# A vision tower on eight cores: the skip term added in PSUM, the gate on VectorE, two-operand conversions and a new instruction order

## The chip, the cores and the metric

The kernel runs as one program on the 8 cores of one Trainium2 chip. Each core works on an eighth of the batch (8 of 64 images) with its own copy of the weights; the cores don't exchange anything. The metric is device time in microseconds of the slowest core, median over runs. A core has TensorE (PE in the profile), VectorE (DVE), ScalarE (ACT), GpSimd (POOL) and SyncE (SP), which issues most of the loads. Each engine takes its own instructions in order and waits on semaphores for the others. TensorE writes to PSUM, eight banks of 2 KB per partition; the other data lie in SBUF.

## What is computed

Two blocks on 196 tokens of 192 channels per image. The part of the reference that the change touches is the second block's mixer and feed-forward:

```python
h = tok(x)                                     # patches (768) -> 192
h = h + attn0(layernorm(h))                    # linear attention with decay, state from image 0
h = h + ffn0(layernorm(h))                     # 192 -> 768 -> 192, gelu
# second block: selective state space mixer, I = 384 channels, N = 16 states
hidden, gate = split(in_proj(layernorm(h)))
u  = silu(conv4(hidden) + conv_b)
ts, Bm, Cm = split(u @ x_proj.T)
dt = softplus(ts @ dt_proj.T + dt_proj_b)
state = exp(A * dt) * state + dt * Bm * u      # scan over the 196 tokens
y  = sum_n(state_n * C_n)
y  = (y + u * D) * silu(gate)                  # the skip term D u and the gate
h  = h + y @ out_proj.T
# second feed-forward, activations and weights quantized
xq = clip(round(x_norm * scale), -128, 127)    # then matmul, silu(gate) * up, again quantized, matmul
```

## The kernel before

**Tiling.** A core's 8 images are two groups g of GB = 4. Activations stand with 4 images x 28 tokens = 112 on the partitions, 7 such tiles j per group, taken in PAIRS p = 0..3 (2, 2, 2 and 1 tile). The state space mixer works with 128 channels on the partitions (c = 0..2) and tokens on the free axis, in four stages s: s = 0 and 2 are the first 112 tokens of group 0 and 1, s = 1 and 3 the last 84. So an operand has 448 or 336 columns. A stage has 48 units i (3 channel blocks x 16 states), 192 in all.

**A unit.** ScalarE writes exp(A dt) to one of three PSUM banks (`exp`, L1067); VectorE, or for 4 states of 16 GpSimd (`pdbu`, L1526), writes dt B u (`dbu`, L1328) to a slot `st` in SBUF; VectorE scans in place (`scan`, L1340); GpSimd multiplies by C (`cmul`, L1537); TensorE adds up the 16 products, transposed, in PSUM (`ssum`, L819). After 16 units ScalarE copies the sum to SBUF (`yt`, L1082), TensorE turns it back into a side bank (`yback`, L830), VectorE adds D u (`ysum`, L1346, writing over u in `hh`), and GpSimd multiplies by silu(gate), which ScalarE left in `yg` (`gated`, L1544). In odd stages `glast` (L1549) scales the last token. Then TensorE does the output projection (`op`, L841). The causal convolution is a sum of four products with diagonal matrices `cdiag` (L783, L786), built by ScalarE from the identity `ident` (L1004).

**The last part** (`back` steps) runs per pair: norm, `round4` on ScalarE, the conversion to bf16 `qx` on VectorE (L1410: subtract a constant, minimum with 127), transposes with the bf16 identity `identb` (`qt`, L858), `fi` (L866), `sgl`, `y2` (L1420), `gain5` (GpSimd, L1564), `peak5`, `step5` (L1395), `rcp5`, `round5`, the conversion `q2` (L1442), transposes (`q2t`, L876), `out` (L886), `o`, `store`.

**The start.** Image 0's tokens are embedded first (`x0tok`, L595), normalized in small steps on VectorE and GpSimd, transposed (`x0tr`, L602) and copied by ScalarE (`x0turn`, L908). Keys, values and gates of image 0 (`k0`, `v0`, `gate`, L618) follow, then per head `a` and `b` (L629) with masks, and transposes of rows of tables (`trab` 0 to 13, L639 and L640, copied by `arow` and `brow`). Ordinary images are embedded by `tok` (L678). Apart from that, the decay rates are made: `ratepick` (L661) is a transpose on TensorE that waits for three loads, the last of them `in_gather_c`; `ratediag` (VectorE, L1210), `rategather` (TensorE, L668) and `rate0` (ScalarE, L933, L935) follow. The quantizer's weight sums are `qsum` (ScalarE, L941, L944). SyncE issues the loads in one queue in program order, ScalarE issues thirteen small ones before its first instruction.

**The order.** The program is written as streams of steps (`setup_steps`, `front_steps`, `scan_steps` and so on), and the table `AT` (L199) gives each step one number. `schedule` sorts all steps by these numbers, and each engine issues its own steps in that order. So the table fixes what stands behind what on every engine, and, by `Plan`, which PSUM bank a step gets.

## Time and profile before

| | |
|---|---|
| median of three runs | 469.65 us (469.56 to 469.97) |
| the profiled execution | 470.97 us |
| span of its slowest core, core 4 | 469.2 us |
| spans of all cores | 462.0 to 469.2 us |
| PE busy, share of the span | 402.2 us, 86% |
| DVE | 370.1 us, 79% |
| ACT | 333.7 us, 71% |
| POOL | 313.1 us, 67% |

The profile is of one execution, on the slowest core. Matmuls are pipelined and their ends are modelled, so a busy TensorE isn't TensorE at its peak. Neighbouring instructions of an engine overlap a little in the records, so that sums of durations are some per cent above the time they take up. Shares over the whole span say little here, since the kernel has parts with different limits; busy time by stretch says more.

### The profile page before, as it was taken

Reading aid. Unit: us, or ns where it says so; the run is one execution under the profiler, and the core shown is the slowest. Engines: PE = TensorE matmul, PEld = TensorE weight load, DVE = VectorE, ACT = ScalarE, POOL = GpSimd, SP = SyncE. Lnnn points to the kernel's source line nnn. Section 1 sums busy time; section 2 is a strip of 40 time slices with the busy share of each in tenths; the row PEclk is TensorE's granted clock in tenths of the full one; section 3 lists DMA queues with packets and bytes.
Section 4 is the critical chain, followed back from the end, with each engine's and each line's share of the span. In section 5 each row is a group of like instructions: output and inputs, shape, how many; then the busy total and the mean of one; then the engine's idle time right before and its main releaser. Section 6 shows DMA issues by size and latency. Waiting matters only on the chain. (4 is left out here: it accounts for less than half of the span.)

```text
span 469.2 us, 7869 instructions; the slowest of 8 cores (462.0 to 469.2 us)
## 1 busy us (share of the span) xinstructions
PE 402.2 (86%) x2379; PEld 332.2 (71%) x2379; DVE 370.1 (79%) x719; ACT 333.7 (71%) x779; POOL 313.1 (67%) x427
## 2 busy tenths in 40 slices
PE   7029999999999999999999989999975976567675
PEld 6019899996789888899866669877744844354545
DVE  0012463443767999999999999999999999999996
ACT  0102345324599879998988997899985888979775
POOL 0000001201157899999999997999997999989962
PEclk9758999999999999999999997999986797658956
DMA  7894010202199000288000696000049500000003
GB/s 220 226 216 109 1 32 0 60 0 60 55 267 294 30 1 0 90 190 196 3 1 2 203 243 188 2 0 1 1 115 222 138 2 0 1 1 1 2 15 88
DMA packets 18267, 38.44 MB, mean 82 GB/s; under 512 B 3649, under 2 KB 13537, under 8 KB 18130
## 3 DMA queue, kind: packets, MB, share of 16 engines
q1 hardware_dynamic: 16498, 37.73, 30.7%
q10 hardware_dynamic: 1728, 0.21, 0.4%
q8 instruction: 19, 0.31, 0.3%
q14 instruction: 22, 0.18, 0.1%
HBM read 36.53 MB, written 1.40 MB: 81 GB/s over the span
## 5 line engine op out<-in xcount | busy, mean ns | idle before, releaser
L1537 POOL TENSOR_TENSOR ssm_mem<-ssm_mem 128x448 f32<-128x448 f32 (+1 forms) x192 | 177.6, 953 | 10.4 <-DVE ssm_mem L1340 9.3
L1340 DVE TENSOR_TENSOR_SCAN ssm_mem<-bank,ssm_mem 128x452 f32<-128x452 f32 (+1 forms) x192 | 176.8, 962 | 5.5 <-ACT bank L1067 3.0
L819 PE MATMUL bank<-ident,ssm_mem 128*112 128x128 f32 (+1 forms) x672 | 106.9, 299 | 14.1 <-POOL ssm_mem L1537 11.0
L1067 ACT ACTIVATE bank<-ssm_mem,amat 128x448 f32<-128x448 f32 (+1 forms) x192 | 107.5, 579 | 7.8 <-DVE ssm_mem L1340 7.0
L819 PEld LDWEIGHTS bank<-ident,ssm_mem 128*112 128x112 f32 (+1 forms) x672 | 83.2, 147 | 36.5 <-POOL ssm_mem L1537 20.1
L1328 DVE TENSOR_TENSOR ssm_mem<-bank,ssm_mem 128x448 f32<-128x448 f32 (+1 forms) x144 | 75.1, 549 | 2.9 <-ACT ssm_mem L1039 1.8
L1526 POOL TENSOR_TENSOR ssm_mem<-ssm_mem 128x448 f32<-128x448 f32 (+1 forms) x48 | 48.9, 1021 | 6.1 <-PE bank L819 6.1
L728 PE MATMUL bank<-xT,wfi 96*128 96x224 f32 (+1 forms) x192 | 35.3, 336 | 0.2
L1067 ACT ACT_TABLE_LOAD x24 | 30.8, 1283 | 4.9 <-DVE bank L1317 4.5
L1483 POOL TENSOR_TENSOR small<-small,nhalf 112x2 f32<-112x2 f32 x6 | 4.2, 693 | 44.9 <-DVE small L1261 44.9
L728 PEld LDWEIGHTS bank<-xT,wfi 96*128 96x128 f32 x192 | 32.6, 192 | 0.9 <-DVE ssm_mem L1346 0.5
L678 PE MATMUL bank<-wtok,front_mem 128*112 128x192 f32 x168 | 31.4, 340 | 0.0
L1496 POOL TENSOR_TENSOR h<-h,xln 112x384 f32<-112x384 f32 (+1 forms) x8 | 7.2, 899 | 35.1 <-DVE xln L1294 35.1
L678 PEld LDWEIGHTS bank<-wtok,front_mem 128*112 128x112 f32 x168 | 28.4, 185 | 1.6 <-issue 1.3
L738 PE MATMUL bank<-wfo,front_mem 128*112 128x192 f32 x168 | 29.1, 328 | 0.2 <-ACT front_mem L984 0.2
L738 PEld LDWEIGHTS bank<-wfo,front_mem 128*112 128x112 f32 x168 | 27.2, 178 | 0.5 <-ACT front_mem L984 0.4
L1210 DVE TENSOR_TENSOR ssm_mem<-bank,ssm_mem 128x768 f32<-128x768 f32 x1 | 1.0, 957 | 30.1 <-PE bank L661 30.1
L1088 ACT ACTIVATE ssm_mem<-ssm_mem 128x4 f32<-128x4 f32 x96 | 17.5, 199 | 7.7 <-DVE ssm_mem L1340 7.4
L1471 POOL TENSOR_TENSOR ssm_mem<-ssm_mem,nhalf 98x2 f32<-98x2 f32 x1 | 0.7, 713 | 33.3 <-DVE ssm_mem L1163 33.3
L866 PE MATMUL bank<-qwi,front_mem 96*112 96x512 bf16 x56 | 19.7, 490 | 2.2 <-DVE small_b L1395 1.3
L961 ACT ACTIVATE xT<-bank 96x448 f32<-96x448 f32 (+1 forms) x24 | 11.5, 487 | 11.0 <-PE bank L580 10.9
L750 PE MATMUL bank<-xT,winp 96*128 96x448 f32 (+1 forms) x48 | 17.5, 497 | 1.6 <-ACT ssm_mem L1053 1.0
(177 smaller groups left out, 801.4 us busy)
## 6 DMA issues: line engine op xcount, KB each, us to landing
ssm_mem<-rows_scratch SPq DMA_DIRECT2D x15, 896.0 KB, 13.0
ssm_mem<-rows_scratch SPq DMA_DIRECT2D x16, 672.0 KB, 7.3
front_mem<-in_xt SPq DMA_DIRECT2D x6, 672.0 KB, 6.9
out_tiles<-h SPq DMA_DIRECT2D x6, 168.0 KB, 2.1
ssm_mem<-in_q_in SPq DMA_DIRECT2D x1, 768.0 KB, 16.2
front_mem<-in_xt SPq DMA_DIRECT2D x2, 336.0 KB, 9.8
ssm_mem<-in_x0t SPq DMA_DIRECT2D x2, 294.0 KB, 4.8
wtok<-in_w_tok SPq DMA_DIRECT2D x2, 288.0 KB, 5.9
```

What stands on the lines that cost most here:

```text
L678: mm = pe.matmul(ps(name, g, p)[0:TT, (j - a) * D:(j - a + 1) * D], xst[:, 2 * (p % 2) + j - a, k, :], wtok[:, k, :], start=k == 0, stop=k ...
L728: mm = pe.matmul(ps(name, g, p, k)[:, m * w:(m + 1) * w], wfi[0:kk, e, hc * 128:(hc + 1) * 128], xT[0:kk, e, a * TT:b * TT], start=e == 0, ...
L738: mm = pe.matmul(ps(name, g, p)[0:TT, (j - a) * D:(j - a + 1) * D], gT[:, hc, (j - a) * TT:(j - a + 1) * TT], wfo[:, hc, :], start=hc == 0 ...
L750: mm = pe.matmul(ps(name, s, c)[:, 0:width(s)], winp[:, e, I + c * 128:I + (c + 1) * 128], xT[0:DH, e, a * TT:b * TT], start=e == 0, stop= ...
L819: mm = pe.matmul(bank[0:rows, YBANK, q * 128:(q + 1) * 128], st[:, i % STBUF, at:at + rows], ident[:], start=n == q == 0, stop=n == N - 1 ...
L866: mm = pe.matmul(ps(name, g, j, half)[0:TT, :], qT[:, e, j * TT:(j + 1) * TT], qwi[:, e, half * FH:(half + 1) * FH], start=e == 0, stop=e ...
L1067: act.activation(carried(ps(name, i), s)[:, :, 1:], images(dt[:, c, :], s), ACT.Exp, scale=amat[:, c, n:n + 1]).then_inc(sems[name], 1)
L1088: act.activation(carry[:, i % UNITS, :], carried(st[:, i % STBUF, :], s)[:, :, LEN[0]], ACT.Copy).then_inc(sems[name], 1)
L1328: dve.tensor_tensor(carried(st[:, i % STBUF, :], s)[:, :, 1:], images(bank[:, UBANK, :], s), images(bc[:, 0, n, :], s), ALU.mult).then_inc ...
L1340: dve.tensor_tensor_scan(st[:, i % STBUF, 0:n], bank[:, i % RATES, 0:n], st[:, i % STBUF, 0:n], 0.0, ALU.mult, ALU.add).then_inc(sems[name ...
L1526: pool.tensor_tensor(carried(st[:, i % STBUF, :], s)[:, :, 1:], images(us, s), images(bc[:, 0, n, :], s), ALU.mult).then_inc(sems[name], 1)
L1537: pool.tensor_tensor(part, part, images(bc[:, 1, n, :], s), ALU.mult).then_inc(sems[name], 1)
```

## The change

It does six things.

- The skip term: `cdiag` gets a fifth diagonal matrix per channel block, D times identity, made by ScalarE with the other four. `yback` becomes one PSUM accumulation: the transposes back, and behind them a matmul of that diagonal with u. An fp32 product like this is two matmuls in the trace. `ysum` is gone.
- The gate: `gated` moves from GpSimd to VectorE. It reads the sum from PSUM and silu(gate) from SBUF and writes `yg`. `tap` and `raw`, which overwrite `hh`, now wait for `yback` in place of `gated`.
- Six of eight `qx` conversions and two of eight `q2` conversions take a second operand: a column `most` that holds 127, repeated along the row, in place of the constant 127.
- `identb` is no longer loaded: it is read as the upper halves of the fp32 identity, every second bf16 element. One load less.
- Small constants move into `wsc`; `hh` is split by parity of the stage (a matter of space).
- Every number of the table `AT` is new.

```diff
-    return steps + [("yt", s, c), ("yback", s, c)] * (s in TURNED) + [("ysum", s, c), ("gated", s, c)] + [("glast", s, c)] * (s % 2)
+    return steps + [("yt", s, c), ("yback", s, c), ("gated", s, c)] + [("glast", s, c)] * (s % 2)
...
+ONE_PORT = dict(qx=[(0, 0), (0, 1), (0, 2), (0, 3), (1, 0), (1, 1)], q2=[(0, 0), (0, 1)])
...
-    quant=[4, 5, 6, 10, 150, 151, 152, 153, 169, 181, 189, 203, 204, 252, 253, 261],
+    quant=[95, 122, 147, 148, 116, 117, 183, 194, 195, 198, 199, 212, 229, 230, 231, 232],
...
-        ident, identb = sb("ident", [128, 128]), sb("identb", [128, 128], BF16)
+        ident = sb("ident", [128, 128])
+        identb = ident[:].bitcast(BF16).rearrange("p (c k) -> p c k", k=2)[:, :, 1]
...
# TensorE, yback
                     pe.wait_ge(*done("yt", s, c))
+                    pe.wait_ge(*done("silu", s, c))
+                    if s == 0:
+                        pe.wait_ge(*done("cdiag", c))
                     for q, (at, rows) in enumerate(y_blocks(s)):
-                        mm = pe.transpose(ps(name, s, c)[:, at:at + rows], yT[0:rows, q * 128:(q + 1) * 128], ident[0:rows, 0:rows])
-                    mm.then_inc(sems[name], 1)
+                        new = rows - (s % 2 and q < 2)
+                        pe.matmul(ps(name, s, c)[:, at:at + new], yT[0:new, q * 128:(q + 1) * 128], ident[0:new, 0:new],
+                                  start=q == 0, stop=False, is_transpose=True)
+                    pe.matmul(carried(ps(name, s, c), s)[:, :, 1:], cdiag[:, c, K, :], images(hh[s % 2][:, c, :], s), start=False, stop=True).then_inc(sems[name], 1)
...
# ScalarE, cdiag
-                    for m in range(K):
-                        ins = act.activation(cdiag[:, c, m, :], ident[:], ACT.Copy, scale=cw[:, c, m:m + 1])
+                    for m in range(K + 1):
+                        ins = act.activation(cdiag[:, c, m, :], ident[:], ACT.Copy, scale=cw[:, c, m:m + 1] if m < K else cvec[:, 2, c:c + 1])
...
# VectorE
+            def integers(name, g, p, to, of):
+                if (g, p) in ONE_PORT[name]:
+                    return dve.scalar_tensor_tensor(to, of, MAGIC, most.unsqueeze(1).to_broadcast(list(of.shape)), ALU.subtract, ALU.min)
+                return dve.tensor_scalar(to, of, MAGIC, 127.0, ALU.subtract, ALU.min)
...
-                elif name == "ysum":
-                    dve.wait_ge(*(done("yback", s, c) if s in TURNED else done("ssum", last_unit(s, c))))
-                    dve.scalar_tensor_tensor(part, part, cvec[:, 2, c:c + 1], total, ALU.mult, ALU.add).then_inc(sems[name], 1)
+                elif name == "gated":
+                    dve.wait_ge(*done("yback", s, c))
+                    dve.wait_ge(*done("sg", s, c))
+                    dve.tensor_tensor(columns, total, columns, ALU.mult).then_inc(sems[name], 1)
...
-                    dve.tensor_scalar(qx[:, a:b], xb[:, a:b], MAGIC, 127.0, ALU.subtract, ALU.min).then_inc(sems[name], 1)
+                    integers(name, g, p, qx[:, a:b], xb[:, a:b]).then_inc(sems[name], 1)
...
# GpSimd
-                elif name == "gated":
-                    pool.tensor_tensor(columns, hh[:, s % 2, c, 0:width(s)].rearrange("p (b j t) -> p b j t", b=GB, t=TC), columns, ALU.mult).then_inc(sems[name], 1)
```

What the new numbers do at the places that matter below is seen in the engines' own orders. (Line numbers of the changed kernel are three higher in the first half.)

TensorE from its start, before the change. L588 is the warm-up, L595 the embedding of image 0, L661 ratepick, L668 rategather, L678 tok, L602 x0tr, L618 keys, values and gates, L629 the tables a and b:

```order
L588 MATMUL bank<-ssm_mem 128x128 x8
L595 MATMUL bank<-wtok,ssm_mem 98x192 x12
L661 MATMUL bank<-ident,ssm_mem 128x16
L668 MATMUL bank<-ssm_mem 32x48 x16
L678 MATMUL bank<-wtok,front_mem 112x192 x6
L602 MATMUL bank<-ident,ssm_mem 96x98 x4
L678 MATMUL bank<-wtok,front_mem 112x192 x6
L618 MATMUL bank<-ssm_mem 128x196 x24
```

The same place in the changed kernel (L598 for L595, L681 for L678, L605 for L602, L621 for L618, L632 for L629):

```order
L591 MATMUL bank<-ssm_mem 128x128 x8
L598 MATMUL bank<-wtok,ssm_mem 98x192 x12
L681 MATMUL bank<-wtok,front_mem 112x192 x6
L605 MATMUL bank<-ident,ssm_mem 96x98 x4
L681 MATMUL bank<-wtok,front_mem 112x192 x6
L621 MATMUL bank<-ssm_mem 128x196 x16
L632 MATMUL bank<-ssm_mem 96x196 x6
L621 MATMUL bank<-ssm_mem 128x196 x8
```

Ratepick and rategather have left this place. They now stand behind 16 of the table transposes (trab 0 to 7) and behind the first two attention outputs.

ScalarE from its last load, before the change. L933 and L935 are rate0, L908 x0turn, L916 the sigmoid of the gate:

```order
L900 DMA ssm_mem<-in_gather_c 128x128
L933 ACT_TABLE_LOAD
L933 ACTIVATE amat<-bank 128x48
L935 ACTIVATE amat<-amat 128x48
L908 ACTIVATE ssm_mem<-bank 96x392
L916 ACT_TABLE_LOAD
L916 ACTIVATE ssm_mem<-bank 128x392 x2
```

And in the changed kernel, with L913 for x0turn, L921 for the sigmoid:

```order
L905 DMA ssm_mem<-in_gather_c 128x128
L913 ACT_TABLE_LOAD
L913 ACTIVATE ssm_mem<-bank 96x392
L921 ACT_TABLE_LOAD
L921 ACTIVATE ssm_mem<-bank 128x392
```

Rate0 stood ahead of x0turn; now x0turn is ScalarE's first step, and rate0 comes behind all arow copies and the quantizer sums.

VectorE around its last scans, before the change. L1340 is the scan, L1346 ysum, L1410 qx, L1442 q2, L1395 step5:

```order
L1340 SCALAR_TENSOR_TENSOR ssm_mem<-bank,ssm_mem 128x340 x5
L1401 RECIPROCAL small_b<-small_b 112x2
L1420 SCALAR_TENSOR_TENSOR front_mem<-bank,small_b,front_mem 112x512 x2
L1346 SCALAR_TENSOR_TENSOR ssm_mem<-ssm_mem,cvec,bank 128x336
L1410 TENSOR_SCALAR front_mem<-front_mem 112x384
L1430 TENSOR_REDUCE small_b<-front_mem 112x1 x2
L1346 SCALAR_TENSOR_TENSOR ssm_mem<-ssm_mem,cvec,bank 128x336
L1442 TENSOR_SCALAR front_mem<-front_mem 112x1024
```

And in the changed kernel. L1351 is the scan, L1154 a conversion with a second operand, L1359 the gate:

```order
L1351 SCALAR_TENSOR_TENSOR ssm_mem<-bank,ssm_mem 128x340 x3
L1414 RECIPROCAL small_b<-small_b 112x2 x2
L1154 SCALAR_TENSOR_TENSOR front_mem<-front_mem,wsc 112x1024
L1433 SCALAR_TENSOR_TENSOR front_mem<-bank,small_b,front_mem 112x512
L1154 SCALAR_TENSOR_TENSOR front_mem<-front_mem,wsc 112x384 x2
L1443 TENSOR_REDUCE small_b<-front_mem 112x1 x2
L1359 TENSOR_TENSOR ssm_mem<-bank,ssm_mem 128x4x3x28
L1408 SCALAR_TENSOR_TENSOR small_b<-small_b 112x2
L1359 TENSOR_TENSOR ssm_mem<-bank,ssm_mem 128x4x3x28
```

One conversion more stands behind the last scan (two qx in place of one, q2 of pair (0,0) ahead of them), and the gates stand where ysum stood.

## Rows read from the trace of the kernel before

**Rows 1.** Spans by core: span, mean granted TensorE clock.

```profile
core 4: 469.2 us, clock 0.899
```

**Rows 2.** Busy us by stretch: PE, PEld, DVE, ACT, POOL; PEclk, DMA share, GB/s.

```profile
12.70:31.60 18.90, 0.04 (x1) 0.00 (x0) 0.00 (x0) 1.28 (x1) 0.00 (x0) 0.63 0.98 227
...
40.70:126.60 85.90, 85.89 (x559) 78.28 (x557) 40.68 (x116) 36.57 (x90) 8.56 (x18) 1.00 0.10 30
...
135.40:214.60 79.20, 78.10 (x511) 69.39 (x510) 75.24 (x113) 71.10 (x171) 71.88 (x81) 0.99 0.42 111
214.60:428.00 213.40, 182.45 (x995) 139.74 (x994) 209.22 (x373) 186.05 (x447) 199.91 (x258) 0.89 0.27 71
```

**Rows 3.** TensorE in order of time: start, us, instruction, idle before and its releaser.

```profile
6.68 6.06 PE L595 MATMUL bank<-wtok,ssm_mem 128*98 128x192 f32 x24 [0.89 <-DMA wtok<-in_w_tok]
31.66 0.28 PE L661 MATMUL bank<-ident,ssm_mem 16*128 16x16 f32 x1 [18.91 <-DMA ssm_mem<-in_gather_c]
33.09 1.85 PE L668 MATMUL bank<-ssm_mem 128*32 128x48 f32 x32 [1.15 <-DVE ssm_mem L1210]
...
38.40 0.50 PE L602 MATMUL bank<-ident,ssm_mem 98*96 98x98 f32 x4
38.74 2.13 PE L678 MATMUL bank<-wtok,front_mem 128*112 128x192 f32 x12
40.70 0.50 PE L618 MATMUL bank<-ssm_mem 96*128 96x196 f32 x2
```

**Rows 4.** ScalarE in order of time, its last load issue to x0turn.

```profile
16.58 0.49 ACTq L900 DMA_DIRECT2D ssm_mem<-in_gather_c  x1
17.10 1.28 ACT L933 ACT_TABLE_LOAD   x1 [17.10 <-issue]
...
38.94 0.49 ACT L908 ACTIVATE ssm_mem<-bank 96x392 f32<-96x392 f32 x1 [3.47 <-PE bank L602]
```

**Rows 5.** Loads: count, KB each, median us from issue to landing.

```profile
ssm_mem<-in_w_outt SPq DMA_DIRECT2D x1, 384.0 KB, 12.4
...
wop<-in_w_op SPq DMA_DIRECT2D x1, 288.0 KB, 13.5
...
ssm_mem<-in_gather_c ACTq DMA_DIRECT2D x1, 64.0 KB, 15.0
```

**Rows 6.** SyncE in order of time: the issue of two of these loads.

```profile
7.03 0.68 SPq L514 DMA_DIRECT2D ssm_mem<-in_w_outt  x1
...
25.74 0.53 SPq L514 DMA_DIRECT2D wop<-in_w_op  x1
```

**Rows 7.** Groups by line and shape: busy us, mean ns of one, idle before.

```profile
L1328 DVE TENSOR_TENSOR ssm_mem<-bank,ssm_mem 128x448 f32<-128x448 f32 x72 | 41.7, 606 | 2.8 <-ACT ssm_mem L1039 1.8 <-PE bank L819 0.6
...
L1544 POOL TENSOR_TENSOR ssm_mem<-ssm_mem 128x448 f32<-128x448 f32 x6 | 6.9, 1147 | 0.0
...
L1346 DVE SCALAR_TENSOR_TENSOR ssm_mem<-ssm_mem,cvec,bank 128x448 f32<-128x448 f32 x6 | 4.0, 660 | 0.0
...
L1294 DVE SCALAR_TENSOR_TENSOR xln<-bank,decp,xln 112x384 f32<-112x384 f32 x6 | 3.6, 606 | 2.7 <-PE bank L714 2.7
```

**Rows 8.** VectorE in order of time: two conversions and two small maxima.

```profile
355.00 4.07 DVE L1410 TENSOR_SCALAR front_mem<-front_mem 112x384 bf16<-112x384 f32 x1
...
360.32 0.34 DVE L1410 TENSOR_SCALAR front_mem<-front_mem 112x384 bf16<-112x384 f32 x1
...
391.41 0.15 DVE L1395 SCALAR_TENSOR_TENSOR small_b<-bank,small_b 112x2 f32<-112x2 f32 x1
...
433.71 0.85 DVE L1395 SCALAR_TENSOR_TENSOR small_b<-small_b 112x2 f32<-112x2 f32 x1
```

**Rows 9.** GpSimd in order of time, beside the first and the last of these.

```profile
357.73 1.13 POOL L1544 TENSOR_TENSOR ssm_mem<-ssm_mem 128x448 f32<-128x448 f32 x1
...
432.34 2.20 POOL L1544 TENSOR_TENSOR ssm_mem<-ssm_mem 128x336 f32<-128x336 f32 x2
```

**Rows 10.** VectorE of core 1 in order of time, the same conversion.

```profile
355.50 0.81 DVE L1410 TENSOR_SCALAR front_mem<-front_mem 112x384 bf16<-112x384 f32 x1
```

More of the change, by code:

```diff
@@ L258 @@
     inp=["tap", "conv"], inpr=["raw"], cmm=["silu"], tsm=["ts"], dtp=["soft"], ginp=["sg"],
-    op=["h3"], yback=["ysum"], gps=["step4"], qt=["qturn"], q2t=["q2turn"], out=["o"], spread=["brow0"])
+    op=["h3"], yback=["gated"], gps=["step4"], qt=["qturn"], q2t=["q2turn"], out=["o"], spread=["brow0"])
 TILED = ("tok", "fo", "op")
@@ L298, in __init__ @@
                 if n == 0:
-                    use(("y", s, c), YBANK, [("yt" if s in TURNED else "ysum", s, c)])
+                    use(("y", s, c), YBANK, [("yt", s, c)])
             else:
@@ L411, in program @@
         cw, cvec = sb("cw", [128, IC, K]), sb("cvec", [128, 5, IC])
-        amat, cdiag = sb("amat", [128, IC, N]), sb("cdiag", [128, IC, K, 128])
+        amat, cdiag = sb("amat", [128, IC, N]), sb("cdiag", [128, IC, K + 1, 128])
         qwi, qwo = sb("qwi", [DH, 2, 2 * FH], BF16), sb("qwo", [128, FC, D], BF16)
@@ L415, in program @@
         wsc = sb("wsc", [128, 16])
-        nhalf, magic, eps = sb("nhalf", [TT, J]), sb("magic", [TT, 1]), sb("eps", [TT, 1])
+        nhalf = sb("nhalf", [TT, J])
+        magic, eps, decp, most = (wsc[0:TT, i:i + 1] for i in (11, 12, 13, 14))
         stats, stats_b = sb("stats", [TT, J, 6]), sb("stats_b", [TT, J, 6])
@@ L795, in _ @@
                         pe.wait_ge(*done("silu", s, c))
-                        mm = pe.matmul(ps(name, s)[0:PROWS, 0:width(s)], wxp[:, c, :], hh[:, s % 2, c, 0:width(s)], start=c == 0, stop=c == IC - 1)
+                        mm = pe.matmul(ps(name, s)[0:PROWS, 0:width(s)], wxp[:, c, :], hh[s % 2][:, c, 0:width(s)], start=c == 0, stop=c == IC - 1)
                     mm.then_inc(sems[name], 1)
@@ L816, in _ @@
                     pe.wait_ge(*done("cmul", i))
-                    if s in TURNED:
-                        for q, (at, rows) in enumerate(y_blocks(s)):
-                            mm = pe.matmul(bank[0:rows, YBANK, q * 128:(q + 1) * 128], st[:, i % STBUF, at:at + rows], ident[:],
-                                           start=n == q == 0, stop=n == N - 1 and q == len(y_blocks(s)) - 1, is_transpose=True)
-                        mm.then_inc(sems[name], 1)
-                        continue
-                    pe.matmul(images(bank[:, YBANK, :], s), ident[:], carried(st[:, i % STBUF, :], s)[:, :, 1:], start=n == 0, stop=n == N - 1).then_inc(sems[name], 1)
+                    for q, (at, rows) in enumerate(y_blocks(s)):
+                        mm = pe.matmul(bank[0:rows, YBANK, q * 128:(q + 1) * 128], st[:, i % STBUF, at:at + rows], ident[:],
+                                       start=n == q == 0, stop=n == N - 1 and q == len(y_blocks(s)) - 1, is_transpose=True)
+                    mm.then_inc(sems[name], 1)
                 elif name == "yback":
@@ L891, in _ @@
         def _(act):
-            for dst, src in ((mask[:], mask_c), (decp[:], decp_c)):
+            for dst, src in ((mask[:], mask_c), (decp, decp_c)):
                 act.dma_start(dst, src).then_inc(begun[2], 16)
@@ L1464, in _ @@
                 if name == "nhalf":
-                    pool.memset(magic[:], MAGIC)
-                    pool.memset(eps[:], LN_EPS)
+                    pool.memset(magic, MAGIC)
+                    pool.memset(eps, LN_EPS)
+                    pool.memset(most, 127.0)
                     pool.memset(nhalf[:], -0.5).then_inc(sems[name], 1)
```

139 lines of the change are left out of this document (67 added, 72 removed).

## The prediction

> **What bounds the kernel now.** I read four views, in this order. First the spans by core: the time is that of the slowest core, core 4, at 469.2 us, which is 1.8 under the 470.97 of its execution [rows 1]. The median of the unprofiled runs is 469.65, 1.3 below the profiled execution; I make the sum against 470.97 and take off 1.3 at the end.
>
> Then busy time by stretch, cut where the program changes its bound [rows 2]. From 12.7 to 31.6 us no engine computes; all they do is one table load. From 40.7 to 126.6, until the rate projection of stage 0, TensorE is busy for 85.89 of 85.90 us. In stage 0 of the scans (135.4 to 214.6) TensorE has 78.10 and VectorE 75.24 of 79.2. From there to the last scan (214.6 to 428.0) VectorE has 209.22 of 213.4, GpSimd 199.91, TensorE only 182.45. The 41 us after that are the feed-forward tail.
>
> Third, TensorE's instructions in order of time [rows 3]: it ends the first embedding at 12.74 and then stands for 18.91 us in front of L661 (ratepick), which waits for the load of in_gather_c. That load is issued last on ScalarE's queue, at 16.58, and lands 15.0 us later, at 31.6 [rows 4, 5]. The engine takes its instructions in order, so the image work behind L661 stands too. Only at 40.70 does the first matmul on attention weights (L618) start.
>
> Last, VectorE beside GpSimd around L1410, the conversion to bf16. On core 4 one conversion of 384 elements takes 4.07 us and a few us later the same one takes 0.34 [rows 8]. It started at 355.00 and ended at 359.07; GpSimd was at work until 357.73 + 1.13 = 358.86 [rows 9]. So it is held until GpSimd pauses.
>
> **The head.** The new order puts ratepick behind trab 0 to 7 and rategather behind the first attention outputs; ScalarE's rate0 goes behind the quantizer sums. The stall then is not in front of the image work. What is late next? Behind the x0 embedding stands the normalization, small steps on VectorE and GpSimd, then x0tr (L602). Before the change it began once ratediag was over, before 33.09, and x0tr began by 38.40 with 12 embedding matmuls at the lower clock in between: at most 5.3 us, so x0tr starts by 12.74 + 5.3 = 18.0 [rows 3]. ScalarE issues loads until 17.1 and then loads a table for 1.28, so x0turn (0.49, L908) ends at 17.10 + 1.28 + 0.49 = 18.9 [rows 4]. The value, gate and decay loads are ahead of in_w_outt in the same queue, and that lands at 7.03 + 12.4 = 19.4 [rows 5, 6]. So the first L618 matmul starts between 18.9 and 19.4 plus 0.7 for wgr, 20.1, instead of 40.70. I take 19.2: 21.5 us earlier. Behind it now come ratepick (0.28) and rategather (1.85) [rows 3], which stood in front of it; at most 2.1, less at the full clock: take 1.5. **The head gives −20.0** (−18.5 to −20.5). From there on TensorE works as densely as before, over the same steps. The later loads hide: in_gather_c at 31.6 is wanted near 40, and the quantizer loads (25.74 + 13.5 = 39.2 [rows 5, 6]) near 50, behind the arow copies on ScalarE.
>
> **D h in PSUM.** TensorE gets 12 fp32 products of 448 or 336 columns, two matmuls each. 12 matmuls of 192 columns take 2.13 us [rows 3], 0.178 each, so by columns 0.41 and 0.31: 0.82 x 6 + 0.62 x 6 = 8.6 us. In stage 0 three of them (2.5) meet a TensorE that is 98.6% busy [rows 2]: between 0 and 2.5 on the path, nearer the upper end since VectorE has 4 us of slack there: **+1.5**. Later stages have 31 us of room on TensorE and they hide. The three extra products with ident in cdiag are ScalarE work between waits and hide too.
>
> **The gate.** VectorE loses 12 ysum (660 ns at 448 columns) and gets 12 multiplies of a PSUM and an SBUF operand, like L1328 (606): 0.054 x 12 = **−0.6** [rows 7]. GpSimd loses 12 gates, six of 1147 ns [rows 7] and six of 336 columns, by columns at least 860: 12 us. It doesn't bound any stretch, VectorE does; what GpSimd gives back is the wait of VectorE for it, at most the 4.2 us that VectorE isn't busy in 213.4. In the tail the chain yback, ysum, gate, output projection gets one GpSimd step (about 1.1) shorter, among other work. The shorter waits and the shorter chain together: **−1.5** (0 to −4).
>
> **The conversions.** Six L1410 and two L1442 become instructions with a second SBUF operand. The nearest row is L1294, 384 elements with two tensors: 606 ns against 340 unheld [rows 7, 8]. That is 0.27 x 5, 0.15 for the half-size one, and for 1024 elements about 0.6 each: **+2.7**. Are they still held? The trace has an instruction of that very kind, step5 (L1395): two elements, two SBUF inputs. It starts at 433.71 and takes 0.85, to 434.56, just as GpSimd's pair of gates ends (432.34 + 2.20 = 434.54) [rows 8, 9]. With its first operand in PSUM (391.41) it takes 0.15 [rows 8]. So a second SBUF operand is no way out, and I leave the holds as they are. The Trainium skill, "SBUF — State Buffer", section "Who interferes with whom", says the same against this edit: a VectorE instruction with two SBUF inputs contends with a GpSimd instruction that reads SBUF. By that rule the trace agrees; were the conversions free, the sum would be that of the first rival.
>
> The hold of 4.07 belongs to core 4: on core 1 the same instruction took 0.81 [rows 10]. It depends on how far GpSimd lags. A new order draws this lot anew, and the core that draws worst sets the time. I take **−2** for the slowest core (0 to −3.3).
>
> **Order and the strided identity.** VectorE's work between stage 1 and the last scan is the same set of steps but for a few that now stand in the tail: with q2 of pair (0,0) and a conversion, the list behind the last scan is about 1 us longer there and as much shorter before. TensorE's bf16 transposes now read every second element; 84 of them, in the tail partly on the path; **+0.5** (0 to 2). New waits of a fully new order can't be read from a trace: ±4.
>
> Sum: −20.0 + 1.5 − 0.6 − 1.5 + 2.7 − 2 + 0.5 = −19.4. 470.97 − 19.4 = 451.6 profiled, less 1.3: **450.3 us** in the unprofiled runs.
>
> **Rivals.**
> 1. The converted instructions aren't held. For: their second operand is a single column repeated, and L1346 with one operand in PSUM runs undisturbed. Against: step5. The held time on core 4 is at least 4.07 − 0.34 = 3.7 for one of them; with the others I put it at 6. Of that 2 is in the sum, so −4 more, and GpSimd's spare time adds −1: 445.
> 2. The head gives back less. TensorE's granted clock fell during the idle stretch (mean 0.63 from 12.7 to 31.6 [rows 2]). In the new order it stops for under 1 us twice before 19, which speaks for the upper level, 2.4 GHz; if it falls to 1.2 GHz all the same, the matmuls until 24 us take twice as long, +5. The other source is new waits in the dense stretch: masks, copies and bank releases of the attention tables in another order. Together +5 to +9: 457.
> 3. Slower than before: the loads set the head, not ratepick's place. One queue delivers everything in order; if what the matmuls behind x0tr want landed as late as in_gather_c or later, TensorE would stop at L618 in place of L661. Each microsecond that the first L618 starts after 19.2 costs one; from about 38.5 on the change is slower, and at 40.7 what is left is the extra work: −19.4 + 21.5 = +2.1 and up to 2 more of TensorE in stage 0, 472. Against it stands in_w_outt at 19.4; for it, that landings are inferred from semaphores. This is also the case in which the new order doesn't do what I read into it.
>
> **How the numbers follow.** Forecast 450 (range of its own 446 to 454): 0.60. Rival 1, 445: 0.14. Rival 2, 457: 0.21, its far end reaching no change with 0.02. Rival 3, 472: 0.05. A measurement of this kernel tells about 0.2% from no change. Faster by over 0.2%: 0.60 + 0.14 + 0.19 = 0.93; same 0.02; slower 0.05. The range for 8 in 10 takes in rival 1 and most of rival 2: 443 to 458.
>
> **What would show it.** In the profile of the changed kernel: TensorE's idle time before ratepick near nothing and the first attention-weight matmul near 19 to 20 us; the first scan near 115 instead of 135.4; no granted clock of 0.5 before 30 us. Stage 0 of the scans at 79 to 82 us. The converted instructions between 0.6 and some us with ends that coincide with ends on GpSimd if I am right, all at 0.6 if rival 1 is. GpSimd's sum down by about 12, TensorE's idle share up in the later stages. Wrong would be: a first scan before 110 or after 120, or a stretch from stage 1 to the last scan whose length differs from 213.4 by more than 7.

## The result, and the profile after

The changed kernel takes **453.15 us** (median of 4 runs, 452.81 to 455.56) beside 469.81 for the kernel before on the same chip (469.56 to 470.81). The ratio is 0.9653, 95% interval 0.9616 to 0.9689. The forecast was 450.3, range 443 to 458. The profiled execution took 452.81 us, 18.16 less than the 470.97 of before; the sum had said 19.4 less. In some executions, whatever the kernel, the cores of one die show a lower granted clock and the time is some per cent longer; such runs are left out of the ranges and ratios below.

The slowest core is now core 5. Its line in the spans by core (span, mean granted clock):

```profile
core 5: 450.7 us, clock 0.930
```

The same stretches as in [rows 2], cut at the same landmarks (first matmul on attention weights, dtp of stage 0, first scan, first scan of stage 1, last scan, end); columns as there, PE, PEld, DVE, ACT, POOL, then clock, DMA share, GB/s:

```profile
20.90:107.20 86.30, 86.30 (x590) 78.47 (x589) 42.95 (x122) 38.26 (x98) 9.02 (x18) 1.00 0.28 69
115.70:195.90 80.20, 79.51 (x520) 70.35 (x519) 75.92 (x116) 71.47 (x170) 70.09 (x78) 1.00 0.48 121
195.90:406.60 210.70, 183.85 (x1009) 137.35 (x1007) 204.61 (x370) 181.17 (x440) 191.12 (x248) 0.91 0.28 72
406.60:450.70 44.10, 31.04 (x193) 22.26 (x191) 36.92 (x91) 31.48 (x60) 29.07 (x58) 0.74 0.09 28
```

The account from core 4 before to core 5 after is made of these landmarks: first scan at 115.7 in place of 135.4, **−19.7**; stage 0 80.2 in place of 79.2, **+1.0**; from there to the last scan 210.7 in place of 213.4, **−2.7**; behind the last scan 44.1 in place of 41.2, **+2.9**. Together −18.5, the difference of the spans (469.2 − 450.7). All the gain lies ahead of the first scan; the rest of the kernel came out 1.2 us longer.

TensorE at the start of the changed kernel, in order of time (compare [rows 3]; L681 is the embedding of images, L605 x0tr, L621 keys, values and gates):

```profile
14.87 3.88 PE L681 MATMUL bank<-wtok,front_mem 128*112 128x192 f32 x12 [3.56 <-DMA front_mem<-in_xt]
18.59 0.50 PE L605 MATMUL bank<-ident,ssm_mem 98*96 98x98 f32 x4
18.93 2.13 PE L681 MATMUL bank<-wtok,front_mem 128*112 128x192 f32 x12
...
20.89 3.32 PE L621 MATMUL bank<-ssm_mem 96*128 96x196 f32 x19
```

The 18.91 us in front of ratepick are gone. In their place stands a wait of 3.56 us for the first images, and behind it 12 matmuls take 3.88 us where the next 12 of the same shape take 2.13. The stretch of those first 12, 14.9 to 18.7, had a granted clock of 0.55. During the wait the clock was still 1.00; it fell to 0.50 (1.2 GHz) at 15.1, just after the work had begun again, and x0tr behind them is late by the wait and by the clock.

```profile
14.90:18.70 3.80, 3.80 (x14) 3.62 (x15) 0.69 (x1) 1.28 (x1) 0.00 (x0) 0.55 1.05 347
```

### The profile page after: what moved, and what is told of

It is laid out like the page before. It is cut to its first block and busy times, and to the rows that moved or that the text cites. A ratio compares the mean times of both kernels' runs of the same rounds, so it can differ in the third digit from the quotient of the medians.

```text
span 450.7 us, 7912 instructions; the slowest of 8 cores (447.5 to 450.7 us)
## 1 busy us (share of the span) xinstructions
PE 402.8 (89%) x2403; PEld 326.3 (72%) x2403; DVE 367.0 (81%) x719; ACT 333.2 (74%) x781; POOL 305.9 (68%) x416
## 5 line engine op out<-in xcount | busy, mean ns | idle before, releaser
L1351 DVE TENSOR_TENSOR_SCAN ssm_mem<-bank,ssm_mem 128x452 f32<-128x452 f32 (+1 forms) x192 | 178.6, 967 | 3.9 <-ACT bank L1072 1.7
L821 PE MATMUL bank<-ident,ssm_mem 128*112 128x128 f32 (+1 forms) x672 | 102.4, 291 | 19.6 <-POOL ssm_mem L1551 18.0
L1072 ACT ACTIVATE bank<-ssm_mem,amat 128x448 f32<-128x448 f32 (+1 forms) x192 | 107.9, 580 | 15.2 <-DVE ssm_mem L1351 14.5
L821 PEld LDWEIGHTS bank<-ident,ssm_mem 128*112 128x112 f32 (+1 forms) x672 | 79.2, 142 | 44.3 <-POOL ssm_mem L1551 30.6
L681 PE MATMUL bank<-wtok,front_mem 128*112 128x192 f32 x168 | 31.2, 341 | 3.6 <-DMA front_mem<-in_xt 3.6
L681 PEld LDWEIGHTS bank<-wtok,front_mem 128*112 128x112 f32 x168 | 28.4, 185 | 5.3 <-DMA front_mem<-in_xt 3.9
L871 PE MATMUL bank<-qwi,front_mem 96*112 96x512 bf16 x56 | 20.7, 512 | 7.9 <-ACT front_mem L1106 4.2
L1491 POOL TENSOR_TENSOR small<-small,nhalf 112x2 f32<-112x2 f32 (+1 forms) x18 | 12.5, 693 | 19.3 <-ACT small L973 19.3
L871 PEld LDWEIGHTS bank<-qwi,front_mem 96*112 96x112 bf16 x56 | 8.7, 171 | 16.1 <-issue 8.0
L1099 ACT ACTIVATE ssm_mem<-ssm_mem 128x4 f32<-128x4 f32 x96 | 15.7, 197 | 5.9 <-PE bank L821 5.9
L1093 ACT ACTIVATE ssm_mem<-ssm_mem 128x4 f32<-128x4 f32 x96 | 16.9, 197 | 4.3 <-DVE ssm_mem L1351 4.2
L989 ACT ACTIVATE front_mem<-bank 128x448 f32<-128x448 f32 (+1 forms) x24 | 11.0, 496 | 8.9 <-PE bank L741 4.9
```

Source lines behind the costliest of these rows:

```text
L681: mm = pe.matmul(ps(name, g, p)[0:TT, (j - a) * D:(j - a + 1) * D], xst[:, 2 * (p % 2) + j - a, k, :], wtok[:, k, :], start=k == 0, stop=k ...
L821: mm = pe.matmul(bank[0:rows, YBANK, q * 128:(q + 1) * 128], st[:, i % STBUF, at:at + rows], ident[:], start=n == q == 0, stop=n == N - 1 ...
L871: mm = pe.matmul(ps(name, g, j, half)[0:TT, :], qT[:, e, j * TT:(j + 1) * TT], qwi[:, e, half * FH:(half + 1) * FH], start=e == 0, stop=e ...
L1072: act.activation(carried(ps(name, i), s)[:, :, 1:], images(dt[:, c, :], s), ACT.Exp, scale=amat[:, c, n:n + 1]).then_inc(sems[name], 1)
L1093: act.activation(carry[:, i % UNITS, :], carried(st[:, i % STBUF, :], s)[:, :, LEN[0]], ACT.Copy).then_inc(sems[name], 1)
L1351: dve.tensor_tensor_scan(st[:, i % STBUF, 0:n], bank[:, i % RATES, 0:n], st[:, i % STBUF, 0:n], 0.0, ALU.mult, ALU.add).then_inc(sems[name ...
```

## The experiments

All kernels ran on 8 cores, each beside the kernel before on the same chip. On the four chips that took part the kernel before had medians of 469.8, 471.2, 471.6 and 472.4 us, so kernels of different chips are compared by their ratios. Stretches are in us on the profiled cores: gate to dtp is from the first matmul on attention weights to the dtp of stage 0, then stage 0, stages 1 to 3, and the tail, from the last scan to the last computation. A span stands for the different cores of one profile.

| kernel | range of runs | ratio to before (95%) | first gate matmul | gate to dtp | stage 0 | stages 1 to 3 | tail |
|---|---|---|---|---|---|---|---|
| before | 469.6 to 470.8 | 1 | 38.1 to 42.0 | 85.9 | 78.8 to 79.4 | 209.6 to 213.4 | 38.1 to 40.1 |
| changed | 452.8 to 455.6 | 0.965 (0.962 to 0.969) | 18.0 to 20.9 | 86.3 to 86.5 | 80.2 | 209.9 to 212.2 | 40.8 to 41.8 |
| order_alone | 462.4 to 467.4 | 0.987 (0.982 to 0.992) | 17.8 to 20.9 | 86.4 | 80.4 | 218.2 to 224.4 | 40.1 to 41.3 |
| order_two_operands | 467.1 to 470.1 | 0.993 (0.989 to 0.997) | 17.5 to 20.6 | 86.4 | 80.4 to 82.6 | 220.3 to 225.6 | 42.4 to 43.1 |
| code_alone | 475.1 to 479.6 | 1.012 (1.007 to 1.017) | 39.0 to 44.2 | 85.9 | 79.1 to 79.2 | 211.7 to 213.1 | 39.7 to 39.8 |
| code_alone_plain | 472.2 to 475.8 | 1.005 (1.002 to 1.007) | 38.1 to 43.4 | 85.9 | 79.1 | 211.4 to 214.4 | 38.3 to 40.1 |
| plain_conversions | 452.5 to 453.6 | 0.962 (0.960 to 0.965) | 18.1 to 21.8 | 86.4 to 89.5 | 80.2 to 82.0 | 208.5 to 212.9 | 39.5 to 39.6 |
| no_skip | 450.3 to 453.6 | 0.972 (0.969 to 0.975), see below | 17.9 to 20.9 | 86.4 | 80.2 to 80.7 | 206.7 to 211.0 | 39.8 to 41.0 |
| after_rate_early | 472.5 to 475.3 | 1.008 (1.005 to 1.010) | 38.6 to 43.0 | 84.9 | 80.2 | 208.5 to 211.0 | 41.1 to 42.1 |
| before_rate_late | 456.7 to 458.4 | 0.972 (0.969 to 0.974) | 18.2 to 21.4 | 93.6 to 95.3 | 78.8 | 208.8 to 211.9 | 38.3 to 40.1 |
| before_head | 450.3 to 452.9 | 0.959 (0.956 to 0.962) | 17.7 to 21.0 | 88.3 to 90.1 | 78.8 to 80.3 | 205.9 to 213.1 | 38.1 to 39.0 |
| best_head | 449.6 to 453.4 | 0.955 (0.951 to 0.960) | 18.3 to 20.5 | 88.3 | 78.8 | 208.7 to 211.7 | 38.5 to 40.1 |
| changed_again | 452.3 to 455.6 | 0.961 (0.957 to 0.964) | 18.5 to 21.6 | 86.4 to 88.1 | 80.2 to 80.3 | 207.8 to 213.3 | 40.8 to 41.8 |

**Order and code apart.** order_alone has the old code with the new table `AT`; ysum stands where the gate stands now, and GpSimd's gate right behind it:

```diff
-    scan00=[..., 475, 476, 575, 576, 618],    # ssum, yt, yback, ysum, gated
+    scan00=[..., 473, 474, 598, 600.5, 601],
```

> The code before in the new order: ysum stands where the gate now stands on VectorE, the gate behind it on GpSimd. Theory (the head gives the gain, the code edits cost about 1 to 2 us net): no skip product in stage 0 and no longer conversions, first scan 20 us earlier, 451 (448 to 454). Rival (the new order fits only the new code, the gate on GpSimd delays the products by C again): the head's 20 us come, but 4 us or more are lost behind the first scan, 457 or more.

code_alone has the new code with the old table, the gate at the number of ysum, or right behind the step `sg` where that came later.

> The changed code in the order before, the gate on VectorE where ysum stood (where that was ahead of silu(gate), right behind it). Theory: the head is as before (first matmul on attention weights near 40, first scan near 134), and skip products and longer conversions cost what the shorter waits give, 470 (468 to 473). Rival (the edits by themselves free VectorE): 466 or less.

My theory fell for order_alone: 464.5 and not 451. The head's 20 us came (first scan at 113 to 116), and some 10 were lost again in stages 1 to 3 (median of the cores 220.1 beside 209.8 before and 210.8 in the changed kernel). GpSimd, by what it waited for from stage 1 on (order_alone, core 6; engine, line, releaser: us, times, longest):

```profile
POOL ssm_mem L1544 <- DVE ssm_mem L1346: 5.7, 5, 2.3
```

and VectorE there, in the same view (L1256 and L849 belong to the last part):

```profile
DVE ssm_mem L1328 <- PE bank L819: 7.8, 7, 2.6
DVE bank L1256 <- PE bank L849: 2.5, 2, 2.3
DVE ssm_mem L1340 <- POOL ssm_mem L1526: 2.0, 2, 1.6
```

The gate stands in GpSimd's queue in front of products by C and waits 5.7 us for ysum; each product that is late makes its sum in PSUM (L819) late, and dbu waits for the slot that the sum frees, 7.8 us in all. In the changed kernel the same view of the same stretch has 1.9 us in the place of the 7.8 and nothing in the place of the 5.7:

```profile
DVE ssm_mem L1339 <- PE bank L821: 1.9, 2, 1.6
DVE bank L1267 <- PE bank L854: 1.6, 1, 1.6
```

In the kernel before, VectorE of core 4 shows neither wait in stages 1 to 3, with the gate on GpSimd there too, so it is the gate's place in the new order that costs. code_alone was 4.8 us slower than before in the median, where I had expected 468 to 473; on the typical core most of it is in stages 1 to 3 (212.8 beside 209.8). So the new order by itself is worth 7 us, the new code by itself costs 5, and both together gain 17: the order was made for the code, and neither half shows what it is worth beside the other. Two reservations: in order_alone I chose the gate's place on GpSimd, and a later place might cost less; and it lacks the skip product as well as the new gate, so the waits point at the gate but no run separates it from ysum.

**The head.** after_rate_early puts four steps back (the diff shows how a step is moved: its number in `AT`):

```diff
-    quant=[95, 122, 147, 148, ...],       # ratepick, ratediag, rategather, rate0
+    quant=[2.2, 2.4, 2.6, 7.5, ...],
```

> The changed kernel with ratepick, ratediag, rategather and rate0 back at the front. Theory: the head's loss comes back whole, first scan near 134, 472.5 (470 to 475). Rival (other steps of the new order take up part of the stall): less than 15 us come back, 468 or less.

before_rate_late does the reverse in the kernel before:

```diff
-    quant=[4, 5, 6, 10, 150, 151, ...],   # the last two are the two qsum
+    quant=[97.5, 123.5, 148.5, 148.7, 150, 151, ...],
```

> The kernel before with only ratepick, ratediag, rategather and rate0 moved: ratepick behind trab 7, rategather and rate0 behind the first attention outputs. Theory (the stall in front of ratepick is the whole of the head's gain): first matmul on attention weights near 19 to 21, everything behind it 19 to 20 us earlier, 450.5 (449 to 453). Rival (the dense stretch needs the rest of the new order too): half of it is lost to new waits before the first scan, 458 to 462.

With the four steps back the changed kernel is slower than the kernel before, at 474.6 (1.008): by the ratios 20 us hang on them, as the theory said. In the kernel before the move gave only 13.7 us. The first matmul on attention weights came at 18 to 21 as forecast, but from there to the dtp it took 94 to 95 us in place of 86. TensorE of its core 7:

```profile
63.24 1.13 PE L668 MATMUL bank<-ssm_mem 128*32 128x48 f32 x32
67.89 0.56 PE L655 MATMUL bank<-wsc,ssm_mem 96*128 96x1 f32 x2 [3.52 <-ACT ssm_mem L944]
```

and the stretches of 5 us around that:

```profile
63.00:68.00 5.00, 1.48 (x35) 1.13 (x33) 1.17 (x6) 3.54 (x8) 0.74 (x2) 0.92 0.00 0
68.00:73.00 5.00, 5.00 (x18) 4.77 (x19) 2.14 (x11) 3.25 (x12) 1.68 (x2) 0.50 0.00 0
```

The quantizer sums (qsum, L941 and L944, 2.7 us) stand behind rate0 on ScalarE, and rate0 now waits for rategather; so TensorE, at qtot (L655), waits for all three. After those 3.52 us it is busy for every microsecond of the next five and has a clock of 0.50: it pays for the wait a second time. In the changed kernel qsum stands ahead of rate0. before_head does that in the kernel before:

```diff
-    quant=[97.5, 123.5, 148.5, 148.7, 150, 151, ...],
+    quant=[97.5, 123.5, 148.5, 148.7, 120.4, 120.6, ...],
```

> The kernel before with the rate steps moved as in before_rate_late, and the two qsum steps of ScalarE ahead of rate0, behind arow 11. Theory (in before_rate_late qsum stood behind rate0, which cost TensorE 3.5 us of waiting at L655 and then the lower clock for the next matmuls): from the first matmul on attention weights to the dtp of stage 0 it is 86 us again in place of 95, first scan 113 to 117, 451 (449 to 453), as good as the changed kernel. Rival (the dense stretch needs the rest of the new order): 91 us or more for that stretch, 456 or more.

It takes 451.2 us, ratio 0.959 (0.956 to 0.962). **Six moved steps in the kernel before, and none of the new code, give as much as the whole change.** Its gate to dtp stretch is 88 to 90, between what the two theories said: 88.3 on seven cores, 5.3 us less than in before_rate_late. On core 7, where it is longest, it holds 0.65 us of idle time and a mean clock of 0.98, which is some 1.8 us of 90; ratepick and rategather, now inside it, take 1.4:

```profile
19.50:109.60 90.10, 89.45 (x590) 81.06 (x590) 41.64 (x117) 39.37 (x93) 8.55 (x18) 0.98 0.31 75
```

What was not run is the new code in the old order with this head, so what the code edits do behind a repaired head is known only together with the rest of the new order.

best_head goes on from there: key weights loaded behind the first images, the first tok behind x0tr, ScalarE's rate loads issued behind x0turn.

```diff
-            load(key_loaded, [(wk, w_key)])          # ahead of the first images
+                        load(key_loaded, [(wk, w_key)])   # behind the value weights
...
+                    # x0turn
+                    for dst, src in ((rlog, a_log), (rpick, pick_c[R:R + N, 0]), (rgath, gather_c)):
+                        act.dma_start(dst, src).then_inc(rates_loaded, 16)
```

> before_head with three moves more in the head: w_key loaded behind the first images and the value weights, the first tok behind x0tr, and ScalarE's three loads for the rates issued behind x0turn. Theory (x0turn waits for ScalarE's issues and for the images, 1.6 to 2.8 us of waiting on TensorE before the first tok): first matmul on attention weights 1 to 3 us earlier on every core, 449 (447.5 to 450.5). Rival (the weights' loads set it): no change, 451.2.

> The changed kernel as it is, on the same chip as best_head. Theory (the head's order is the whole of its gain, the rest costs 1 to 3 us): 453, and 2 to 4 us above best_head. Rival (before_head only drew a better chip): within 1 us of best_head.

The first matmul on attention weights did not come earlier (18.3 to 20.5): with the table load at 12.96 ScalarE is ready, and now the embedding of image 0 and TensorE's 24 matmuls of tok are what is late. Core 4:

```profile
16.23 0.54 PE L602 MATMUL bank<-ident,ssm_mem 98*96 98x98 f32 x4 [2.90 <-DVE ssm_mem L1167]
16.61 4.08 PE L678 MATMUL bank<-wtok,front_mem 128*112 128x192 f32 x24
20.53 3.65 PE L618 MATMUL bank<-ssm_mem 96*128 96x196 f32 x21
```

So the three further moves are worth nothing that was measured (0.955 beside 0.959). Beside the changed kernel on the same chip, at 0.961, best_head is lower in every term but gate to dtp (in stages 1 to 3 by the median of the cores, 209.4 beside 212.7), by 0.5% in the ratios; the intervals overlap (0.951 to 0.960 and 0.957 to 0.964). That the kernel before with the new head is at least as fast as the change is shown; that it is faster, by 2 to 4 us, is likely.

**The conversions.** plain_conversions empties the list, code_alone_plain does the same to code_alone, order_two_operands adds the list to order_alone:

```diff
-ONE_PORT = dict(qx=[(0, 0), (0, 1), (0, 2), (0, 3), (1, 0), (1, 1)], q2=[(0, 0), (0, 1)])
+ONE_PORT = dict(qx=[], q2=[])
```

> The changed kernel with all conversions in their first form, the constant 127. Theory 1 (a second operand only makes them longer, holds stay): 0.2 us less for each of 384 elements and 0.5 for each of 1024, 451 (450 to 452.5). Theory 2 (the first form waits through several GpSimd instructions in a row, 4.07 us for one on core 4 before, the second form only for the one that runs): stages 2 and 3 get 2 to 6 us longer on the slowest core, 455 to 459.

> code_alone with the conversions in their plain form. Theory (the second operand makes conversions longer and stretches GpSimd's instructions beside them, 1 to 3 us behind the last scan and in stages 2 and 3): 473.5 against code_alone's 476. Rival (the gate and the skip product in an order not made for them cost the 5 us): 475.5 or more.

> The code before in the new order, as in order_alone, with the conversions' second operand added: what still differs from the changed kernel is ysum, the gate on GpSimd and the skip product. Theory (the 12 us between order_alone and the changed kernel come from the gate on GpSimd, which stands in front of products by C that VectorE waits for): little changes, stage 1 stays at 67 against 64.8, 462 (459 to 465). Rival (they come from held conversions): 455 or less.

Plain conversions in the changed kernel: no change in the time (452.9, 0.962 beside 0.965 and 0.961), and the tail 1 to 2 us shorter. That agrees with neither theory whole: stages 1 to 3 got no longer, and the gain of the shorter form is there but did not reach the time. In the profiled execution the slowest core, core 6, had lost 3 us between gate and dtp. In the old code in the new order the second operand cost some 3 us by the ratios (0.993 for 0.987; the intervals overlap), and the tail got longer beyond doubt, 42.4 to 43.1 for 40.1 to 41.3. Stage 1 stayed at 67 to 69 us beside 65. That alone doesn't clear held conversions, since the second operand turns out not to free them (the next experiment). But plain_conversions does: it has the plain form as order_alone has it, and its stage 1 takes 64.8. In code_alone the second operand cost 0.8% by the ratios and 1 us by the medians (475.98 and 474.90), which doesn't settle it between the two expectations. In no pair did the second operand make the kernel faster. Two rows of the changed kernel show what it costs: VectorE's conversion (L1154), and GpSimd's products behind the last scan,

```profile
L1154 DVE SCALAR_TENSOR_TENSOR front_mem<-front_mem,wsc 112x384 bf16<-112x384 f32 x5 | 3.1, 641 | 0.0
...
L1154 DVE SCALAR_TENSOR_TENSOR front_mem<-front_mem,wsc 112x1024 bf16<-112x1024 f32 x2 | 2.5, 1228 | 0.0
```

```profile
404.26 5.17 POOL L1551 TENSOR_TENSOR ssm_mem<-ssm_mem 128x336 f32<-128x336 f32 x5
```

and the same five products in plain_conversions (core 1), with the plain form beside them:

```profile
404.77 4.65 POOL L1551 TENSOR_TENSOR ssm_mem<-ssm_mem 128x336 f32<-128x336 f32 x5
```

**The hold by itself.** holds is a kernel of its own that computes nothing of the reference and writes zeros. VectorE's instructions are released one by one, each as one of GpSimd's products has begun:

```diff
+for k in range(held // 2):                 # GpSimd; the second half waits for the product before
+    pool.tensor_tensor(prod[:, k % 8, :], st[:], cc[:], ALU.mult).then_inc(pooled, 1)
...
+dve.wait_ge(pooled, ((part * 4 + n) * REP + k) * EACH + 1)
+kind((part + 1) * REP + k).then_inc(ended, 1)
```

> A kernel of its own that computes nothing of the reference and writes zeros: first VectorE alone runs 12 conversions of 112 x 384 in the plain form, 12 with the column as second operand, 12 maxima of 2 elements from two SBUF inputs (the form of step5) and 12 with the first operand in PSUM. Then the same again while GpSimd runs 144 products of 128 x 448 back to back, each of VectorE's instructions released just as a product has begun, and once more with every product waiting for the one before it. Theory 1 (all that read two SBUF operands or use the plain form are held until GpSimd pauses): plain, two operands and the small maximum take 1 to 1.1 us, the PSUM form 0.15, and back to back some take 2 us and more. Theory 2 (the column as second operand frees the conversion): 0.55 throughout for it, 1 and more for the plain form. Theory 3 (holds through several products depend on the form): plain over 2 us in places, two operands never over 1.1.

VectorE of core 2 in order of time, one row of each kind: 12 alone, then one of 12 beside GpSimd back to back (L354 plain, L357 two operands, L360 the small maximum, L363 the same from PSUM), and the last row the plain form where each product waits for the one before:

```profile
4.27 3.31 DVE L354 TENSOR_SCALAR qa<-xb 112x384 bf16<-112x384 f32 x12
7.50 5.71 DVE L357 SCALAR_TENSOR_TENSOR qb<-xb,most 112x384 bf16<-112x384 f32 x12
13.12 0.93 DVE L360 SCALAR_TENSOR_TENSOR sa<-small 112x2 f32<-112x2 f32 x12
...
16.10 1.27 DVE L354 TENSOR_SCALAR qa<-xb 112x384 bf16<-112x384 f32 x1 [1.24 <-POOL prod L381]
...
56.55 1.47 DVE L357 SCALAR_TENSOR_TENSOR qb<-xb,most 112x384 bf16<-112x384 f32 x1 [2.10 <-POOL prod L381]
...
99.40 1.07 DVE L360 SCALAR_TENSOR_TENSOR sa<-small 112x2 f32<-112x2 f32 x1 [2.10 <-POOL prod L381]
...
138.50 0.16 DVE L363 SCALAR_TENSOR_TENSOR sb<-acc,small 112x2 f32<-112x2 f32 x1 [2.19 <-POOL prod L381]
...
177.71 0.36 DVE L354 TENSOR_SCALAR qa<-xb 112x384 bf16<-112x384 f32 x1 [3.22 <-POOL prod L384]
```

All twelve of a kind agree to 0.01 us. Theory 1 holds in its main part: plain 0.35 alone and 1.27 beside GpSimd, two operands 0.55 and 1.47, the small maximum 0.15 and 1.07, so all three gain the same 0.92; with the first operand in PSUM 0.16, free. **The second operand frees nothing; it only makes the conversion 0.20 us longer.** Each was held for exactly one product and never for two, which is against theories 1 and 3 where they speak of 2 us and more. Where a product waits for the one before, VectorE gets in between (0.36), and the product that starts just behind it takes 1.30 in place of 1.13.

**The skip product.** no_skip leaves the product of the diagonal D with u out, so the term D u is missing from its output:

```diff
-                    pe.matmul(carried(ps(name, s, c), s)[:, :, 1:], cdiag[:, c, K, :], images(hh[s % 2][:, c, :], s), start=False, stop=True).then_inc(sems[name], 1)
+                    mm.then_inc(sems[name], 1)
```

> The changed kernel without the product of the diagonal D and u in PSUM, so the skip term is missing from its output. Theory (three of them are on TensorE's path in stage 0, the others hidden): stage 0 1 to 2.5 us shorter, all else the same, 451.7 (450.3 to 452.7). Rival (VectorE sets stage 0 and the later gates wait for yback): within 0.5 us of the changed kernel, or 3 us and more below it where the gates wait.

Stage 0 is 80.2 on six cores, as with the product, so it is hidden where I put it on the path. What shortens is the end of stage 2: its last 24 units take 40.9 to 41.0 us on five cores in place of 41.7 to 41.9 on six cores of the changed kernel's first profile (38.9 to 43.0 beside 39.7 to 43.4 over all cores of its two profiles). The lower clock there is not what the product brings. Six us at the same place of stage 2, core 5 of the changed kernel and then core 5 of no_skip:

```profile
331.00:337.00 6.00, 4.51 (x12) 2.60 (x12) 4.59 (x9) 3.86 (x9) 5.72 (x7) 0.50 1.06 196
```

```profile
329.40:335.40 6.00, 4.83 (x13) 3.01 (x14) 4.74 (x11) 3.91 (x9) 5.32 (x7) 0.50 1.05 229
```

TensorE is at 0.50 in both. What differs are two waits of VectorE for TensorE just behind, 1.63 and 1.61 us with the product and 1.25 and 1.23 without. The second is for a sum in PSUM (L821), and the product stands in front of it, first with it, then without:

```profile
338.51 1.37 PE L836 MATMUL bank<-ssm_mem,cdiag 128*128 128x448 f32 x2
339.72 1.91 PE L821 MATMUL bank<-ident,ssm_mem 128*112 128x128 f32 x16
```

```profile
336.51 2.78 PE L821 MATMUL bank<-ident,ssm_mem 128*112 128x128 f32 x16
```

The product takes 1.37 us at the lower clock, but the 16 matmuls behind it already run faster, so that 0.4 is left of it in this wait; why the other wait is 0.4 longer stays open. The time of the kernel is too scattered to price the product by it: the two runs in the table are 450.3 and 453.6, and the ratio of 0.972 would be 458, which fits neither. By the stretches it costs the typical core 0.8 us, in stage 2.

## Why the prediction was right, and where it missed

The time fell 2.9 us above the forecast and inside its own range of 446 to 454. By its steps, in the profiled execution:

- **The stall in front of ratepick, −20.0.** Measured −19.7 on the slowest core, and after_rate_early and before_head show it from both sides. Within it two errors cancelled. The first L621 on the slowest core started at 20.89 and not at 19.2, since the images came late and TensorE then ran at the lower clock. The forecast had no term for the load of the images: I had let TensorE stop for under 1 us and said that no granted clock of 0.5 would be seen before 30 us. And the stretch up to the dtp, which now holds ratepick and rategather, grew by 0.4 (86.3 for 85.9) and not by 1.5.
- **"So TensorE works as densely as before" held only because qsum had moved too.** I had named new waits as rival 2 (+5 to +9) without their place; before_rate_late has one, 3.5 us at qtot and the clock behind it, 5 us in all (93.6 on most cores, 88.3 once qsum has moved).
- **The skip product, +1.5 in stage 0.** Stage 0 grew by 1.0, but not by this: it is 80.2 without the product, 80.4 in order_alone, and 79.1 in code_alone. The order costs the microsecond. The size of the product was near: where the clock was full a pair of 448 columns takes 0.93 us for my 0.82. The 24 matmuls are busy for 11.6 us and not 8.6, as some of them ran at the lower clock (1.37 for the pair above). The mean of 588 ns in the first row counts the overlap of neighbouring records; 6.0 us for 12 is 500 ns each:

```profile
L836 PE MATMUL bank<-ssm_mem,cdiag 128*128 128x448 f32 x12 | 6.0, 588 | 0.0
L836 PE MATMUL bank<-ssm_mem,cdiag 128*128 128x336 f32 x12 | 5.6, 560 | 0.0
```

```profile
344.44 0.93 PE L836 MATMUL bank<-ssm_mem,cdiag 128*128 128x448 f32 x2
```

- **"Later stages hide them" failed at one place**, the end of stage 2, where TensorE had spare time but ran at the lower clock, with the product and without: 0.8 us.
- **The gate, −0.6, and what GpSimd gives back, −1.5.** The gate takes 605 ns as forecast. GpSimd's busy sum fell by 7.2 (313.1 to 305.9) and not by 12, since its products and powers got longer; with plain conversions it is 304.9, so the second operand accounts for 1 us of that and the rest is open. That the move matters in the new order is what order_alone points to, where it is missing and some 10 us are lost. In the sum it is not seen as a gain against before, since before had its own order for it.

```profile
L1359 DVE TENSOR_TENSOR ssm_mem<-bank,ssm_mem 128x448 f32<-128x448 f32 x6 | 3.5, 605 | 0.0
```

- **The conversions, +2.7 and still held.** The length: 1 to 2 us in the tail, nearer +2 than +2.7. The hold: right, and holds measures it. Here the rule of the Trainium skill that the prediction cited ("SBUF — State Buffer", "Who interferes with whom") and the runs agree: 1.47 beside GpSimd for 0.55 alone. The trace of the changed kernel alone could have misled, since most of its conversions take 0.54 to 0.56; they happened to start between two of GpSimd's instructions.
- **The hold of 4.07 on the worst core, −2.** Stages 1 to 3 gave −2.7 on the slowest core, and that was luck. On six of eight cores of the kernel before they took 209.6 to 209.9 us; only cores 0 and 4, which had a hold of 3.78 and 4.07, took 213.3 and 213.4. The changed kernel has 209.9 to 212.2 in its first profile, but 213.3 on four cores in changed_again, without a hold over 2.6. Nor are long holds gone. Before, every core had one of 2.62 us in stage 3 too, through three products of GpSimd in a row:

```profile
412.80 2.62 DVE L1410 TENSOR_SCALAR front_mem<-front_mem 112x384 bf16<-112x384 f32 x1
```

  After, one of 2.34 stands at a small maximum in stage 3 on every core, with three instructions of GpSimd beside it:

```profile
372.91 2.34 DVE L1408 SCALAR_TENSOR_TENSOR small_b<-small_b 112x2 f32<-112x2 f32 x1
```

```profile
372.75 0.89 POOL L1540 TENSOR_TENSOR ssm_mem<-ssm_mem 128x336 f32<-128x336 f32 x1
373.60 1.63 POOL L1551 TENSOR_TENSOR ssm_mem<-ssm_mem 128x336 f32<-128x336 f32 x2
```

- **The strided identity, +0.5.** It costs nothing that the trace shows: the shortest of the 84 transposes take 210 ns, and took 209 to 211 before.
- **The tail.** In the sum it would have become about 1 us shorter or stayed; it is 2.9 longer. With plain conversions it is 39.6 in place of 40.8 to 41.8, so 1 to 2 us are the second operand's; the rest, 1 us, is the longer list behind the last scan, which I had taken as moved from stage 3 at no cost. This is the term that puts the time above the forecast.

One sign came out the other way: TensorE's idle share in stages 1 to 3 fell, from 14.5% (182.45 busy of 213.4) to 12.7% (183.85 of 210.7), where I had said that it would rise.

Of the rivals, the first (conversions not held, 445) is refuted by holds. The second had the lower clock in the head right, but for 12 matmuls and 1.8 us, not 5. The third (loads set the head) comes near the 1.7 us that were lost, but the load was that of the first images, in front of L681, and not that of the weights in front of L621. What I missed altogether is that code and order don't add up: +5 and −7 apart, −17 together. The sum came out near because it was made for both at once, and because the −2 for the holds was met by a draw of the cores while the tail came out 2.9 longer.

## What to carry to other kernels

When a change moves everything and edits much, look first for the one wait in the trace that is longest on an in-order engine and try its move alone: here six moved steps gave as much as the whole change, and no gain of the code edits shows beside them. A step that is moved takes its successors on every engine with it; one step left behind (qsum) cost 3.5 us of waiting and nearly 2 more at the lower clock behind it. And measure code edits in the order that was made for them as well as in the old one, since an edit that costs 5 us in the one can be what the other stands on.
